# Embedded tokens stored by residue on the way out, residual added in plain order, and turned rows and router logits taken from one product

**Profiler page.** How to read it: one execution, slowest core, us unless ns; L and a number is a source line. 1 busy time by engine, 2 the same in 40 slices (tenths; PEclk the granted TensorE clock), 3 DMA queues, 4 the chain that set the end, 5 groups by cost and what they waited for, 6 DMA issues and landing times.

```text
span 1514.1 us, 31758 instructions
## 1 busy us (share of the span) xinstructions
PE 1399.3 (92%) x7902; PEld 1132.4 (75%) x7902; DVE 1184.0 (78%) x3088; ACT 1018.1 (67%) x2283; POOL 795.4 (53%) x887
## 2 busy tenths in 40 slices
PE   5999999999999999999998999999969999999950
PEld 4677888888888888888886777777758888888830
DVE  2989898898989899898995788888856666666653
ACT  2787787888878887887885777777645555555520
POOL 1575444444444444444442477777765556655555
PEclk8999999999999999999998999999979999999985
DMA  3423222222222222222234688766577766667767
GB/s 88 149 85 139 85 81 90 75 90 87 98 81 84 86 79 90 75 97 87 90 114 158 245 280 268 253 256 238 186 265 249 248 239 242 243 240 248 248 237 304
DMA packets 115925, 249.58 MB, mean 165 GB/s; under 512 B 15504, under 2 KB 70944, under 8 KB 112928
## 3 DMA queue, kind: packets, MB, share of 16 engines
q1 hardware_dynamic: 94640, 209.63, 38.8%
q0 software_dynamic: 14368, 32.25, 6.7%
q10 hardware_dynamic: 6864, 7.09, 1.4%
HBM read 100.78 MB, written 92.56 MB: 128 GB/s over the span
## 4 chain that ended last, share of the span: by engine, by line
PE 77%; DVE 7%; DMA 6%; issue 4%; POOL 3%; ACT 1%; SPq 1%; POOLq 0%; DVEq 0%; ACTq 0%
PE bank L351 17%; PE bank L352 15%; PE bank L353 15%; PE bank L1508 9%; PE bank L1439 5%; PE bank L1533 5%; POOL sorted_scratch L770 2%; PE bank L1573 2%; DMA hch<-h_scratch 2%; PE bank L1645 2%; PE bank L1670 1%; PE bank L1429 1%; PE bank L1582 1%; DMA sorted_scratch<-trow,posi 1%; DMA yroom<-y_scratch 1%
## 5 line engine op out<-in xcount | busy, mean ns | idle before, releaser
L635 POOL TENSOR_TENSOR prob<-expo,inv 92x368 f32<-92x368 f32 x256 | 204.6, 799 | 415.6 <-DVE inv L1123 415.6
L797 POOL DMA_INDIRECT y_scratch<-ytok,tin x212 | 205.4, 969 | 139.7 <-issue 70.3
L1368 DVE SCALAR_TENSOR_TENSOR hid_l<-bank,hid_h 128x512 fp32r<-128x512 f32 x212 | 146.4, 691 | 132.2 <-ACT hid_h L986 132.2
L986 ACT ACTIVATE hid_h<-bank 128x512 fp32r<-128x512 f32 x212 | 126.8, 598 | 151.2 <-PE bank L353 151.1
L770 POOL DMA_INDIRECT sorted_scratch<-trow,posi x184 | 180.5, 981 | 67.8 <-issue 50.3
L1508 PE MATMUL bank<-z,xnT 128*92 128x368 f32 x512 | 200.1, 472 | 0.0
L1116 DVE TENSOR_REDUCE peak<-bank 92x4 f32<-92x368 f32 x256 | 136.0, 531 | 70.6 <-PE bank L1508 70.5
L846 ACT ACTIVATE z<-bank 128x368 f32<-128x368 f32 x256 | 122.0, 477 | 63.8 <-PE bank L353 56.4
L885 ACT ACTIVATE w2s<-bank 128x368 fp32r<-128x368 f32 x256 | 122.4, 478 | 45.8 <-PE bank L353 41.2
L892 ACT ACTIVATE expo<-cent 92x368 f32<-92x368 f32 x256 | 130.2, 508 | 30.2 <-DVE cent L1128 27.7
L1143 DVE TENSOR_TENSOR w2s<-bank,w2s 128x368 fp32r<-128x368 f32 x256 | 136.1, 532 | 5.3 <-ACT w2s L885 2.5
(11 more groups left out here) (202 smaller groups left out, 3789.9 us busy)
## 6 DMA issues: line engine op xcount, KB each, us to landing
ax_scratch<-val SPq DMA_DIRECT2D x64, 736.0 KB, 3.5
arow<-ax_scratch SPq DMA_DIRECT2D x23, 2048.0 KB
w1t<-w1s SPq DMA_DIRECT2D x53, 512.0 KB, 3.0
w2t<-w2s SPq DMA_DIRECT2D x53, 512.0 KB, 3.0
tin<-sorted_scratch SPq DMA_DIRECT2D x53, 260.0 KB, 2.9
xin<-in_x_dram SPq DMA_DIRECT2D x32, 372.0 KB
h_scratch<-hT SPq DMA_DIRECT2D x32, 184.0 KB, 7.0
hch<-h_scratch SPq DMA_DIRECT2D x23, 256.0 KB
```

The source lines that it names most:

```text
L635: nc.gpsimd.tensor_tensor(prob[:, k % 2], expo[:, k % 2], inv[:, k % 2].unsqueeze(2).to_broadcast([S, HH, S]), ALU.mult).then_inc(prob_kep ...
L797: pool.indirect_dma_start(out=y_dram, out_offset=bass.IndirectOffsetOnAxis(ap=tin[:, b, r, D:D + 1].bitcast(I32), axis=0), in_=ytok[:, b % ...
L1368: V.scalar_tensor_tensor(hid_l[:, f], hid_ps[f][:], 0.0, hid_h[:, f].bitcast(F32), ALU.max, ALU.subtract).then_inc(hidl_kept, 1)
```

**Timings so far.**

| what | value |
|---|---|
| median of three runs | 1517.02 us |
| profiled execution | 1516.28 us, span 1514.1 us |
| busy share of the span | PE 92%, DVE 78%, ACT 67%, POOL 53% |
| stage one, 200 to 400 us | PE busy 199.35 of 200 us, POOL 83.85, granted clock 1.00 |
| stage two, 900 to 950 us | PE busy 46.96 of 50 us, DVE 42.66, ACT 36.67, POOL 39.51; DMA share 0.82 |
| residual adds of two neighbouring chunks start at | 941.54 and 953.08 us; later 1012.93 and 1024.51 us |
| `aT_l`, a VectorE subtraction over plain 128x512 | 690 ns (the mean of 138 in the page) |

**Task.**

```
h = patches(x) @ W + b                     # 128 x 92 tokens = 11776 rows of 128
h = h + attn(layernorm(h), Wq, Wk, Wv, Wlt)  # 8 heads; last step: a_flat @ Wlt, K = 1024
t = layernorm(h)
logits = t @ Wr + br                       # 8 experts
keep the 2 largest gates of each row
out = h + sum over the 2 experts of gate * (relu(t @ W1[e] + b1[e]) @ W2[e] + b2[e])
```

**Change tried.** GpSimd copies each group's tokens from `hT` into `hP`, in which tokens 4t + r lie together for each r; the store and the load of `h_scratch` then move four pieces per partition instead of one. The residual add reads and writes in plain order. The identity and the router weights stand side by side in `turnw` (128 + 9 columns), so one product of 137 columns per row block gives the turned rows and the logits, in two banks; VectorE copies all nine logit columns out instead of one. ScalarE's copy of the rows to `h1tok` (`keep_res`) waits for that copy (`lean_kept`) instead of the turned rows (`res_done`).

```diff
             def store_h(g):
-                at_least(sp, h_kept, g + 1)
-                dst = h_dram[:, g * GT:(g + 1) * GT] if isinstance(g, int) else h_dram[:, bass.ds(g * GT, GT)]
-                sp.dma_start(dst, hT[:]).then_inc(h_out, 16)
+                at_least(sp, hp_kept, g + 1)
+                n = GT // RT
+                dst = h_turns[:, :, g * n:(g + 1) * n] if isinstance(g, int) else h_turns[:, :, bass.ds(g * n, n)]
+                sp.dma_start(dst, hP[:]).then_inc(h_out, 16)
...
-                sp.dma_start(hch[q][:], cols).then_inc(a_in[q], 16)
+                sp.dma_start(hch[q][:].rearrange("d (r p) -> d r p", r=RT), cols).then_inc(a_in[q], 16)
...
+            def turn_round(g):
+
+                pool_waits((h_kept, g + 1), (h_out, 16 * g))
+                nc.gpsimd.tensor_copy(hP[:], hT[:].rearrange("d (t r) -> d r t", r=RT)).then_inc(hp_kept, 1)
...
+                if k == 1 and exists(g + 1):
+                    turn_round(g + 1)
...
             def keep_h(g):
                 at_least(act, h_done, g + 1)
                 at_least(act, htok_done, g)
-                at_least(act, h_out, 16 * g)
+                at_least(act, hp_kept, g)
...
             def keep_res(c, q):
-                at_least(act, res_done, c + 1)
+                at_least(act, lean_kept, c + 1)
...
-                A(dst, tok_ps[:].rearrange("p (r d) -> p r d", r=RT), ACT.Copy).then_inc(res_kept, 1)
+                A(dst.rearrange("p (a b) d -> p a b d", a=2), hl_ps[:, :, :, 0:D], ACT.Copy).then_inc(res_kept, 1)
...
-                V.tensor_tensor(h1[:, q].rearrange("d (r p) -> d r p", r=RT), proj_ps[:].rearrange("d (r p) -> d r p", r=RT),
-                                hch[q][:].rearrange("d (p r) -> d r p", r=RT), ALU.add).then_inc(h1_kept, 1)
+                V.tensor_tensor(h1[:, q], proj_ps[:], hch[q][:], ALU.add).then_inc(h1_kept, 1)
 
             def keep_lean(c):
-                at_least(dve, lg_done, c + 1)
+                at_least(dve, res_done, c + 1)
                 at_least(dve, square_kept, 2 * c)
-                V.tensor_copy(lean[:].unsqueeze(2), lg_ps[:, :, NE:NE + 1]).then_inc(lean_kept, 1)
+                V.tensor_copy(lgraw[:].rearrange("p (a b) e -> p a b e", a=2), hl_ps[:, :, :, D:LW]).then_inc(lean_kept, 1)
...
             def turn_h(c, q):
+
                 at_least(pe, h1_kept, c + 1)
                 at_least(pe, trow_kept, 2 * c)
                 at_least(pe, res_kept, c)
                 for r in range(RT):
-                    ins = nc.tensor.transpose(tok_ps[:, r * D:(r + 1) * D], h1[:, q, r * P:(r + 1) * P], ident[:])
+                    ins = mm(hl_ps[:, r // 2, r % 2], h1[:, q, r * P:(r + 1) * P], turnw[:], start=True, stop=True)
                 ins.then_inc(res_done, 1)
-
-            def logits(c, q):
-
-                at_least(pe, mask_kept, c)
-                for r in range(RT):
-                    ins = mm(lg_ps[:, r], h1[:, q, r * P:(r + 1) * P], wrc[:], start=True, stop=True)
-                ins.then_inc(lg_done, 1)
```

More of the change, by code:

```diff
@@ L46 @@
 AC = H * D // P
+LW = D + NE + 1
 ROWW = D + 2
@@ L103, in build @@
     y_dram = nc.dram_tensor("y_scratch", (Y_ROWS, D), F32, kind="Internal").ap()
+    h_turns = h_dram.rearrange("d (r t) -> d r t", r=RT)
     ax_in = ax_dram.rearrange("(b f h i) -> b f h i", f=D, h=H, i=S)
@@ L119, in build @@
         ones = sb("ones", [P, P])
-        before = sb("before", [P, P])
+        turnw = sb("turnw", [D, LW])
+        before, wrc = turnw[:, 0:P], turnw[:, D:LW]
         closing = ExitStack()
@@ L134, in build @@
         wrs = sb("wrs", [D, NE])
-        wrc = sb("wrc", [D, NE + 1])
         brs = sb("brs", [P, NE])
@@ L191, in build @@
         val = sb("val", [D, 2, GB, HH, S], stack=first)
+        hP = sb("hP", [D, RT, GT // RT], stack=first)
         w1last_a = w2room[:].rearrange("p e n -> p (e n)")[:, 2 * H * GT:2 * H * GT + NE // 2 * FF]
@@ L219, in build @@
         sb("behind_tiles", [P, 1072], stack=second)
-        lean = sb("lean", [P, RT], stack=second)
+        lgraw = sb("lgraw", [P, RT, NE + 1], stack=second)
+        lean = lgraw[:, :, NE]
         varB = sb("varB", [P, RT], stack=second)
@@ L276, in build @@
         fourth.close()
-        bank = [ctx.enter_context(nc.psum_tensor(f"bank{i}", [P, 512], F32)) for i in range(8)]
+        bank = [ctx.enter_context(nc.psum_tensor(f"bank{i}", [P, 512], F32))[:] for i in (0, 1)]
+        pair_ps = ctx.enter_context(nc.psum_tensor("pair_ps", [P, 1024], F32))
+        bank += [pair_ps[:, 0:512], pair_ps[:, 512:1024]]
+        bank += [ctx.enter_context(nc.psum_tensor(f"bank{i}", [P, 512], F32))[:] for i in (4, 5, 6, 7)]
         front_ps, score_ps, probT_ps, mix_ps, val_ps = bank[0:2], bank[2:4], bank[4:6], bank[6], bank[7]
         opening_x, opening_z = ((front_ps[1], bank[2]), (bank[4], bank[5])), (front_ps[1], bank[2], bank[3], bank[4])
-        turn_ps, proj_ps, tok_ps = (bank[0], bank[1], bank[4], bank[7]), bank[2], bank[3]
-        count_ps, logit_ps = bank[5], bank[6]
-        lg_ps = logit_ps[:, 0:RT * (NE + 1)].rearrange("p (r e) -> p r e", r=RT)
+        turn_ps, proj_ps, count_ps = (bank[0], bank[1], bank[4], bank[7]), bank[6], bank[5]
+        hl_ps = pair_ps[:].rearrange("p (a n) -> p a n", a=2)[:, :, 0:2 * LW].rearrange("p a (b w) -> p a b w", b=2)
+        tok_ps = [hl_ps[:, r // 2, r % 2, 0:D] for r in range(RT)]
         xt_ps, hid_ps, y_ps, yt_ps = bank[0], bank[1:5], bank[5:7], bank[7]
@@ L297, in build @@
         x_in = [sem("x_in0"), sem("x_in1")]
+        hp_kept = sem("hp_kept")
         xT_done, xT_kept, h_done, h_kept, h_out = (sem(n) for n in ("xT_done", "xT_kept", "h_done", "h_kept", "h_out"))
@@ L316, in build @@
             "wrc_done", "wrc_kept", "lean_kept", "square_kept", "var2_kept", "rstd2_kept", "shift_kept"))
-        lg_done, route, mask_kept, gap_kept, gapexp_kept, count_done, posi_kept = (sem(n) for n in (
-            "lg_done", "route", "mask_kept", "gap_kept", "gapexp_kept", "count_done", "posi_kept"))
+        route, mask_kept, gap_kept, gapexp_kept, count_done, posi_kept = (sem(n) for n in (
+            "route", "mask_kept", "gap_kept", "gapexp_kept", "count_done", "posi_kept"))
         trow_kept, res_done, res_kept, goal_kept = (sem(n) for n in (
@@ L447, in load_a @@
                 if isinstance(c, int):
-                    rows, cols = ax_rows[c * CT:(c + 1) * CT, :], h_dram[:, c * CT:(c + 1) * CT]
+                    rows, cols = ax_rows[c * CT:(c + 1) * CT, :], h_turns[:, :, c * P:(c + 1) * P]
                 else:
-                    rows, cols = ax_rows[bass.ds(c * CT, CT), :], h_dram[:, bass.ds(c * CT, CT)]
+                    rows, cols = ax_rows[bass.ds(c * CT, CT), :], h_turns[:, :, bass.ds(c * P, P)]
                 sp.dma_start(arow[q][:], rows.rearrange("(p r) n -> p r n", p=P)).then_inc(a_in[q], 16)
-                sp.dma_start(hch[q][:], cols).then_inc(a_in[q], 16)
+                sp.dma_start(hch[q][:].rearrange("d (r p) -> d r p", r=RT), cols).then_inc(a_in[q], 16)
             load_x(0, 0, 0)
@@ L658, in low_xtok @@
                 nc.gpsimd.tensor_tensor(xtok_l[:, q], xtok[:], xtok_h[:, q].bitcast(F32), ALU.subtract).then_inc(xtokl_kept, 1)
+            def turn_round(g):
+                pool_waits((h_kept, g + 1), (h_out, 16 * g))
+                nc.gpsimd.tensor_copy(hP[:], hT[:].rearrange("d (t r) -> d r t", r=RT)).then_inc(hp_kept, 1)
+            turn_round(0)
             root(0)
@@ L930, in keep_squares @@
                 for r in range(RT // 2 * half, RT // 2 * (half + 1)):
-                    ins = A(square[:, r], tok_ps[:, r * D:(r + 1) * D], ACT.Square, scale=D ** -0.5, bias=lean[:, r:r + 1],
+                    ins = A(square[:, r], tok_ps[r], ACT.Square, scale=D ** -0.5, bias=lean[:, r:r + 1],
                             accum_out=varB[:, r:r + 1])
@@ L940, in keep_trow @@
                 for r in range(RT // 2 * half, RT // 2 * (half + 1)):
-                    ins = A(trow[:, q, :, r, 0:D - 1], tok_ps[:, r * D:(r + 1) * D - 1].unsqueeze(1).to_broadcast([P, 2, D - 1]),
+                    ins = A(trow[:, q, :, r, 0:D - 1], tok_ps[r][:, 0:D - 1].unsqueeze(1).to_broadcast([P, 2, D - 1]),
                             ACT.Identity, scale=rstdB[:, q, r:r + 1], bias=shift[:, q, r:r + 1])
@@ L1199, in take_logits @@
                 at_least(dve, rstd2_kept, c + 1)
-                V.scalar_tensor_tensor(shift[:, q], lean[:], D ** 0.5, rstdB[:, q], ALU.mult, ALU.mult).then_inc(shift_kept, 1)
-                link(c, V.tensor_tensor(lg[:], lg_ps[:, :, 0:NE], wide(rstdB[:, q]), ALU.mult))
+                V.scalar_tensor_tensor(shift[:, q], lean, D ** 0.5, rstdB[:, q], ALU.mult, ALU.mult).then_inc(shift_kept, 1)
+                link(c, V.tensor_tensor(lg[:], lgraw[:, :, 0:NE], wide(rstdB[:, q]), ALU.mult))
                 link(c, V.tensor_tensor(lg[:], lg[:], brs[:].unsqueeze(1).to_broadcast([P, RT, NE]), ALU.add))
@@ L1257, in _ @@
```

(6 more changed lines are left out.)

**Estimate beforehand.** It took TensorE to bound stage one (0 us) and no engine to be free for long in stage two's 11.5 us period; 22 periods at about 1.0 us gave 1517 + 22 = 1539 us. It predicted 1537 us, in 1519 to 1555.

**Effect.** The edit cost 0.93% of the run time.

| | before | after |
|---|---|---|
| median | 1516.5 us (10 runs, 1512.84 to 1525.52) | 1531.25 us (10 runs, 1528.25 to 1533.77) |
| ratio to before | | 1.0093, 95% interval 1.0075 to 1.011 |
| span of the profiled execution | 1514.1 us | 1529.7 us |
| first and last residual add start | 834.71 and 1095.71 us | 837.02 and 1110.72 us |
| mean of the 22 periods between them | 261.00 / 22 = 11.86 us | 273.70 / 22 = 12.44 us |

A period is the time from the start of one chunk's residual add to the start of the next one's. Of the 15.5 us by which stage three starts later, 2.3 stand before the first residual add, 12.7 in the 22 periods of stage two, and 0.5 behind them. From its first product on `hid_h` to its last, stage three takes 341.1 us and 341.4 us.

The account below looks back on a forecast made before the run.

Parts of the forecast that it names:

- one new wait: Stage two: ScalarE's row copy must wait for VectorE's `lean`, so the period grows by about 1.0 us; slower had chance 0.75.
- The residual add in plain order: Stage two, VectorE: the add falls from 1083 ns to about 690 ns, 0.4 us per chunk.
- The joint product: Stage two, TensorE: eight short logit instructions (about 0.8 us) go, nine columns per transposing product come; 0.3 us net saved.
- GpSimd's copy: Stage one: the new copy costs 0.6 to 1.1 us per group and fits in GpSimd's idle time.
- 1.0 us on each of 22 periods: Stage two: each period grows by about 1.0 us, shorter add already counted; 22 us over 22 periods.
- the scatters: Stage two, late chunks: GpSimd's scatters, nearly back to back, hide a little of the loss; no size given.
- stage one: Bound by TensorE, with GpSimd's new copy fitting in idle time: 0 us.
- The shorter add: Stage two, VectorE: with it `lean` ends some 0.2 us earlier.
- The row copy: Stage two, ScalarE: the copy of the rows starts about 1.85 us later.
- ScalarE was to absorb 0.89 us: Stage two: 0.65 + 0.24 us of idle time behind the row copy absorbs part of its delay; about 1.0 us remains.
- the hoped-for gain: Stage two: late row copy costs nothing, add and merged product give 0.3 us per chunk, 1510 us; faster had chance 0.14.

**Why the forecast of slower was right, and where its size was off.**

**The main cause.** The forecast put the loss on one new wait, and the runs show it there. ScalarE, which copies the chunk's rows to `h1tok`, was made to wait for VectorE's small copy of the logit columns. VectorE reaches that copy only after the residual add, one split, the weighing and placing of the previous chunk and a second split, about 4 us after the add started. While it waits ScalarE does nothing else, since each engine of this kernel works in the fixed order of its program: its next copy of turned data, the squares, the last splits, and with them the routing and the next residual add all come later. That wait alone, put into the old kernel, gave 1532.77 us beside 1518.45 us, ratio 1.0085 (1.0065 to 1.0104). The changed kernel with only the order of the two readers turned round gave 1517.64 us beside 1518.45 us, ratio 0.9995 (0.9985 to 1.0004). The change as a whole measured 1.0093 (1.0075 to 1.011). So the wait is the loss, and the rest of the change moves nothing that these runs can tell from zero.

**Why a wait is there at all.** The rows and the logits now come from one product and lie in the same two banks of PSUM; before, they lay in two different banks, and ScalarE's copy of the rows waited only for the turned rows themselves. The Trainium skill, "PSUM — Partial Sum Buffer", section "PSUM bank collisions raise a hardware error", says that two engines must not touch one bank in the same quadrant of partitions at once, reads against reads included. No run here shows a collision, as each kernel that holds both in one bank orders the two copies. What the runs show is the price of the order: with VectorE's copy first the old kernel takes 14 us more (1532.77 beside 1518.45 us), and with ScalarE's first the changed kernel takes no more than the old one (0.9995).

**Steps that held.** The residual add in plain order takes 688 ns for 1083; 0.4 us was expected. The joint product saves about 0.26 us of TensorE in the chunk looked at: from the start of the transposes to the next turned block it was 1.27 us (942.87 to 944.14), and is 1.01 us (948.32 to 949.33); 0.3 us was expected. GpSimd's copy, put at 0.6 to 1.1 us, takes 842 ns and hides in idle time: the kernel with the storage by residue alone ran at 0.999 (0.9978 to 1.0002) of the old one. In the one chunk that the estimate was worked out from, the period grew from 11.54 to 12.54 us, the 1.0 us that was forecast.

**The step that missed: 1.0 us on each of 22 periods, 22 us in all; measured 0.58 us, 12.7 us.** The period before was read off one of the shorter chunks, 11.54 us, and taken for all. Its mean is 11.86 us, while the mean after the change, 12.44 us, is close to the 12.54 us of the chunk looked at. So 0.32 of the missing 0.42 us per period lie in the old kernel, whose periods were longer than that one chunk, and 0.10 us in the new one. Split by place:

| periods | before | after | difference |
|---|---|---|---|
| first 8 (the transfers of `w2` run, and their splitting) | 95.38 us | 97.99 us | 0.33 us each |
| last 14 | 165.62 us | 175.71 us | 0.72 us each |

In the first eight the old kernel ran at 11.92 us, held by something else as well. Before TensorE turns a chunk it waits for that chunk's loads, of which `hch` lands last: the one issued at 858.77 us takes 10.73 us. TensorE's waits for it in these eight periods, in all, times and longest, before (834 to 930 us) and after (834 to 935 us):

```profile
PE bank L1573 <- DMA hch<-h_scratch: 3.7, 4, 1.1
...
PE bank L1590 <- DMA hch<-h_scratch: 1.0, 1, 1.0
```

The late row copy runs partly in the shadow of that load. The eight periods grew by 2.6 us where the forecast has 8, and of the 5.4 us between them the 2.7 us of waiting that are gone make half. This is argued from the rows, and the other half stays open. The forecast had named the scatters as what might hide a little, and not the loads.

In the last fourteen, eight periods grew by 0.93 to 1.10 us, as forecast, and four by 0.57 to 0.66 us. The two longest old ones, 12.55 and 12.97 us, got shorter, by 0.39 and 0.11 us. Into the one of 12.55 us falls a wait of TensorE for a load, of 1.11 us:

```profile
965.57 0.65 PE L1573 MATMUL bank<-ident,arow 128*128 128x128 f32 x4 [1.11 <-DMA hch<-h_scratch]
```

Why four periods grew by less, and what makes the last one long in both kernels, was not tested. In the kernel after, TensorE's products wait for no load in these fourteen.

**The time before stage two.** The forecast gave stage one nothing, and 2.3 of the 15.5 us stand before the first residual add. They are not put down to the change. The changed kernel with the readers' order turned round has the same stage one, and its first add starts at 833.86 us, sooner than the old kernel's 834.71. From 100 to 200 us these two show a mean granted clock of 1.00 (full speed, 2.4 GHz), and the changed kernel, which starts its first add at 837.02 us, one of 0.98. The other two kernels also show 0.98 there, and start at 835.43 us (only the wait added to the old kernel) and 838.31 us (only the storage by residue). These are single profiled executions.

**Small misses within the microsecond.** The shorter add was to bring the copy of the logit columns 0.2 us forward. It ends 4.13 us after the start of the add, against 4.15 before: the split that follows the add waits 0.37 us for ScalarE's `aT_h`, so most of what the add gave was lost at once. The row copy was forecast 1.85 us later and came 2.18 us later (4.29 for 2.11 us after the add). ScalarE was to absorb 0.89 us of it and absorbed 1.11: the first square starts 5.26 us after the add (952.65 - 947.39) for 4.19 (945.73 - 941.54), which is 1.07 us later. That the two misses nearly cancel, and the chunk meets 1.0 us, is luck.

**Where the hoped-for gain is.** With ScalarE's copy of the rows put first, the shorter add and the joint product are both there, 0.4 us of VectorE and 0.26 us of TensorE per chunk, yet the period falls only from 11.86 to 11.75 us, and the time not measurably. The groups of GpSimd by line, 905 to 1095 us, of that kernel (readers' order turned round):

```profile
L787 POOL DMA_INDIRECT sorted_scratch<-trow,posi x130 | 128.1, 985 | 42.1 <-issue 38.1 <-DVE varB L1201 2.8 <-ACT trow L958 0.9
L778 POOL TENSOR_TENSOR rstdB<-varB,power 128x4 f32<-128x4 f32 x16 | 16.6, 1038 | 2.8 <-DVE varB L1201 2.6
```

Busy and idle together are 128.1 + 42.1 + 16.6 + 2.8 = 189.6 of 190 us, and 38.1 of the 44.9 us of idle time are the gaps of about 0.3 us between one scatter and the next, in which the profile shows nothing that GpSimd waits for; only 6 to 7 us are waits for others. Eight scatters at 0.985 + 0.3 us and one root at 1.04 us make 11.3 us per chunk. This is an estimate, from these rows, of the floor under the period, and it leaves less than half a microsecond to be won by any other engine. The loads are a second hold. TensorE's products still wait for `hch` in the first eight periods of that kernel:

```profile
PE bank L1590 <- DMA hch<-h_scratch: 3.3, 5, 1.9
```

Which of the two stops the gain was not tested: neither a kernel with fewer or cheaper scatters was run, nor one with shorter loads.

**What to carry to other kernels.**

When two results are put into one PSUM bank, their readers get an order; choose it by when each reader comes to it in its own program. In this kernel it was right to let the engine that arrives first and has much behind it (ScalarE) read first, and the one that comes late wait for it. And take the period of a repeated stage from its first and last instruction, not from one chunk: the chunks here that a load held as well paid less of the new wait.

**What was not expected.**

The store of the embedded tokens, cut from one piece of 1472 bytes per partition to four of 368, landed sooner after its issue, not later: a median of 5.0 us for 7.0. From the issues of transfers of the kernel after:

```profile
h_scratch<-hP SPq DMA_DIRECT2D x32, 184.0 KB, 5.0
```

The Trainium skill, "DMA: Bandwidth & Descriptors", section "Specifications", puts the smallest piece for full rate at 512 bytes; by that rule these stores should lose. The packets under 512 bytes rose from 15504 to 31888 in the whole kernel, and no loss from them can be seen: the kernel with the storage by residue and the plain add alone ran at 0.999 of the old time. The DMA share in stage one (300 to 500 us) is only 0.24, so this says nothing of a stage that is full of transfers. Why they land sooner stays open.

The load of the residual in four pieces took its queue 0.58 us to issue in the chunk shown, for 0.34 us before, and this too did not reach the time.
